# A two-layer perceiver block: gate logits from raw rows, group statistics per batch, and a first fill split by batch

## What was changed

Four things change. The copy of the context that comes first is loaded by batch and not by feature half; ScalarE evacuates the first text projection and makes two of the eight strided context copies that GpSimd made; the tanh of the first step is taken in two halves. The routers transpose the raw rows, multiply them with the gate, and put mean and deviation in afterwards; ScalarE makes the normed rows; the memory matmuls of the first router move behind its row numbers. The group norm takes its statistics per batch with the batch-norm instruction, out of PSUM, merges them with two accumulated matmuls, applies scale and shift straight from PSUM (three of four quarters on ScalarE, one on VectorE), and both statistics matmuls of half 1 stand ahead of the output projection of half 0. The expert loop is written out for eight experts where it looped twice over four, with the first counts read earlier; a multiplication by `hn_w` moves ahead of the deviation that it needed.

```diff
-            for q in range(NQ):
+            for b in range(2):
+                sp.dma_start(ctxT[:, :, b], ctx_cols[:, :, b]).then_inc(sem(f"ctx{b}_in"), 16)
+            sp.dma_start(x[:, 1:], x_rows[:, 1:]).then_inc(sem("x_in"), 16)
+            for q in range(1, NQ):
...
             # ScalarE, ahead of the first tanh
+            act.wait_ge(sem("txt_mm"), 2)
+            act.activation(txs[:, 0].rearrange("p k t -> p (k t)"), bank[TB[0][1]][:], ACT.Copy)\
+               .then_inc(sem("txs0_ready"), 1)
             act.wait_ge(sem("tr_ready"), 1)
             for kt in range(KT):
                 act.activation(lnT[:, kt, P:TOK], bank[kt][:, P:TOK], ACT.Copy).then_inc(sem(f"lnT{kt}_ready"), 1)
+            for k in range(KT):
+                ins = act.activation(*phases(0, k), ACT.Copy)
+            ins.then_inc(sem("phase0_ready"), 1)
...
-            for n in range(NQ * PAIRS):
+            act.wait_ge(sem("h_first"), 1)
+            act.activation(pairs_h[0][:, 0], pairs_h[0][:, 0], ACT.Tanh)
+            act.wait_ge(sem("h_dve"), 1)
+            act.wait_ge(sem("h_pool"), 1)
+            act.activation(pairs_h[0][:, 1], pairs_h[0][:, 1], ACT.Tanh).then_inc(sem("h_tanh"), 1)
+            for n in range(1, NQ * PAIRS):
...
             # TensorE, the router
-                warm(8, 5)
-                if l == 0: (memory matmuls, ln_transpose)
+                warm(8, 4)
+                for q in range(NQ):
+                    pe.wait_ge(sem("xr_ready"), NQ * l + q + 1)
+                    for kt in range(KT):
+                        ins = pe.transpose(bank[kt][:, q * P:(q + 1) * P], x[:, q, kt * P:(kt + 1) * P], ident)
...
-                        ins = pe.matmul(bank[7][32 * q:32 * q + 32, 384:384 + P], g[:, kt, :],
-                                        lnT[:, kt, q * P:(q + 1) * P], ...)
-                pe.wait_ge(sem("lgT_ready"), l + 1)
-                pe.transpose(bank[5][:, 0:P], lgT[:], ident).then_inc(sem("lg_tr"), 1)
+                        ins = pe.matmul(bank[5][:, q * E:(q + 1) * E], lnT[:, kt, q * P:(q + 1) * P], g[:, kt, 0:E], ...)
...
             # VectorE, the router
-                layer_norm(k, n, None, meanwhile)
+                for q in range(NQ):
+                    dve.wait_ge(sem("xr_ready"), NQ * l + q + 1)
+                    ins = dve.bn_stats(bn[:, q, :], x[:, q, :])
...
                 lnT_half(kt_)
+                link(dve.tensor_tensor(lgm[:], bc(mv[:, :, 0], 2, E), bc(gsum[:, l, :], 1, NQ), ALU.mult))
...
+                link(dve.tensor_tensor(lgm[:], lg_ps, lgm[:], ALU.subtract))
+                link(dve.tensor_tensor(lg[:], lgm[:], bc(rstd[:], 2, E), ALU.mult))
...
             # TensorE, end of the second attention
-            group_mean(2)
+            group_sums(1)
+            group_spread(1)
             out_proj(1, 0, R("ro", KT, D))
-            group_mean(3)
             out_proj(1, 1, R("ro", KT, D))
...
             # VectorE, the group norm
-                link(dve.tensor_tensor(o3(k), o3(k), bc(mean, 2, S), ALU.subtract))
-                link(dve.tensor_tensor(sq, o3(k), o3(k), ALU.mult))
-                dve.tensor_reduce(gstat[:, k, :], sq, AX_X, ALU.add).then_inc(sem("gsum_ready"), 1)
+                for b2 in range(2):
+                    for q in range(NQ):
+                        ins = dve.bn_stats(gst[:, k, 2 * q + b2, :], bank[RB[k][b2]][:, q * S:(q + 1) * S])
...
             # every engine's expert loop
-            with eng.Fori(0, 2) as half:
-                counts = [tile_counts(eng, half * SLOTS)]
-                for s in range(SLOTS):
+            counts = [known or tile_counts(eng, 0)]
+            for e in range(E):
```

More of the change, by code:

```diff
@@ L289, in tile_counts, with all_tiles, ahead @@
         def tile_counts(eng, e):
-            return (eng.value_load(meta[0:1, 0, bass.ds(e, 1)], min_val=1, max_val=4),
-                    eng.value_load(meta[0:1, 1, bass.ds(e, 1)], min_val=0, max_val=NT_MAX - 1))
-        def all_tiles(eng, tile):
-            with eng.Fori(0, 2) as half:
-                counts = [tile_counts(eng, half * SLOTS)]
-                for s in range(SLOTS):
[L300 to L305, removed]
+            return (eng.value_load(meta[0:1, 0, e:e + 1], min_val=1, max_val=4),
+                    eng.value_load(meta[0:1, 1, e:e + 1], min_val=0, max_val=NT_MAX - 1))
+        def all_tiles(eng, tile, known=None):
+            counts = [known or tile_counts(eng, 0)]
+            for e in range(E):
+                def ahead():
+                    if e + 1 < E:
+                        counts.append(tile_counts(eng, e + 1))
+                nt, first = counts[e]
+                with eng.Fori(0, nt) as t:
+                    tile(e, first + t, ahead)
         @block.sync
@@ L335, in _, with load_row @@
                 sp.wait_ge(sem(f"meta{l}"), 1)
+                known = tile_counts(sp, 0)
                 sp.wait_ge(sem(f"scattered{l}"), 16 * 2 * NQ)
-                def load_row(s, half, n, ahead):
+                def load_row(e, n, ahead):
                     sp.wait_ge(sem(f"row_used{l}"), n + 1)
@@ L475, in lnT_half, with ffn_loop, tile @@
                 act.activation(lnT[:, 0, :], bank[0][:], ACT.Copy).then_inc(sem("lnT0_ready"), 1)
[L477 to L482, removed]
+            def ffn_loop(l, tile_body, known):
+                def tile(e, n, ahead):
+                    tile_body(e % SLOTS, n, ahead)
+                all_tiles(act, tile, known)
             for part, cols in (("a", slice(0, 4 + P + KT * D)), ("b", slice(4 + P + KT * D, W_N))):
@@ L495, in _ @@
                 act.activation(lnT[:, kt, P:TOK], bank[kt][:, P:TOK], ACT.Copy).then_inc(sem(f"lnT{kt}_ready"), 1)
+            act.wait_ge(sem("pool_const"), 3)
+            for b in range(2):
+                act.wait_ge(sem(f"ctx{b}_in"), 16)
+            for k in range(KT):
+                ins = act.activation(*phases(0, k), ACT.Copy)
+            ins.then_inc(sem("phase0_ready"), 1)
             def exp_scores(q):
@@ L645, in _ @@
                     act.activation(vz_v[:, :, c, c, :], v_ps[:, :, c, :], ACT.Copy).then_inc(sem("vz_ready"), 1)
+            for k in range(KT):
+                act.wait_ge(sem("gsh_ready"), k + 1)
+                for b2 in range(k, 2):
+                    for q in range(NQ):
+                        b = 2 * q + b2
+                        ins = act.activation(oT[:, k, b * S:(b + 1) * S], bank[RB[k][b2]][:, q * S:(q + 1) * S],
+                                             ACT.Identity, bias=gsh[:, k, b:b + 1], scale=gsc[:, k, b:b + 1])
+                ins.then_inc(sem("oT_odd1"), 1)
             lnT_half(4)
+            rows_norm(1, 5)
             act.wait_ge(sem("gd_ready"), 2)
             act.activation(ge[:], gd[:], ACT.Exp).then_inc(sem("ge_ready"), 1)
+            act.wait_ge(sem("meta1"), 1)
+            known1 = tile_counts(act, 0)
             last_evac(1)
@@ L772, in _ @@
                                                V(w)[0:S, kt * P:(kt + 1) * P], ident[0:S, 0:S])
+                    pe.wait_ge(sem("c_in"), 16)
+                    for l in range(2):
+                        for kt in range(KT):
+                            ins = pe.matmul(bank[1][:, 2 * KT * S + l * E:2 * KT * S + (l + 1) * E], C("ones"),
+                                            V(f"gw{l}", KT, 32)[:, kt, 0:E], start=(kt == 0), stop=(kt == KT - 1))
                     ins.then_inc(sem("gate_tr"), 1)
@@ L901, in _ @@
                     scores0(i + 3)
+                if i == 2 * NQ - 1:
+                    pe.wait_ge(sem("mem_norm"), 1)
+                    pe.wait_ge(sem("sc_shift"), 6)
+                    for h in range(2):
+                        ins = pe.transpose(bank[5][:, h * P:(h + 1) * P],
+                                           mpr[:, 4 * h:4 * h + 4, :].rearrange("p b n -> p (b n)"), ident)
+                    ins.then_inc(sem("mp_tr"), 1)
                 turn0(i)
@@ L906, in _ @@
             values0(2 * NQ - 1)
[L909 to L914, removed]
             out_proj(0, 1, V("wo", KT, D))
             def route(l, k, n):
-                warm(8, 5)
[L920 to L927, removed]
+                warm(8, 4)
+                for q in range(NQ):
+                    pe.wait_ge(sem("xr_ready"), NQ * l + q + 1)
+                    for kt in range(KT):
+                        ins = pe.transpose(bank[kt][:, q * P:(q + 1) * P], x[:, q, kt * P:(kt + 1) * P], ident)
+                ins.then_inc(sem("tr_ready"), 1)
                 for half in ("lnT0_ready", "lnT1_ready"):
@@ L950, in route @@
                 ins.then_inc(sem("pos_mm"), 1)
-                warm(12, 4)
+                if l == 0:
+                    pe.wait_ge(sem("qv_ready"), 2)
+                    for q in range(NQ):
+                        ins = pe.matmul(bank[MB[q // 2]][:, (q % 2) * D:(q % 2 + 1) * D], ptm[:, q, :],
+                                        qv[:, q // 2, :], start=True, stop=True)
```

(67 more changed lines are left out.)

217 lines of the change are left out of this document (122 added, 95 removed).

## What the kernel has to compute

```python
x = x + L0_xattn(layernorm(x), ctx)     # additive attention: tanh over every (row, ctx row) pair, 8*64*256*256 values
x = x + L0_attn(layernorm(x))           # 16 heads, softmax within blocks of 64
x = x + L0_ffn(layernorm(x))            # 8 experts, top 2
x = x + L1_xattn(ctx, layernorm(x))     # memory from ctx windows; h = rmsnorm(h + rmsnorm(memory)*mn_w)*hn_w
x = x + L1_attn(layernorm(x))           # 16 heads, decay mask, then a group norm, then Wout
x = x + L1_ffn(layernorm(x))            # 8 experts, top 2, exact gelu

# additive attention, per batch
h = tanh(txt_proj[:, None] + feat_proj[:, :, None] + b);  rho = h @ w

# routing, in both ffn blocks
logits = layernorm(x) @ gate_w (+ gate_b)
topv, topi = top_k(logits, 2);  probs = softmax(topv)

# group norm of L1_attn: one mean and variance for each batch of 64 columns and head of 16 features
mean = mean(c, axis=(2, 3));  var = var(c, axis=(2, 3))      # c: batch, head, 16, columns
c = (c - mean) / sqrt(var + eps) * gn_weight + gn_bias
```

## The kernel as it stood

| | before |
|---|---|
| median of 3 runs | 632.05 us (631.61 to 632.61) |
| profiled execution, its own time | 633.2 us |
| its span | 631.4 us |
| TensorE / VectorE / ScalarE / GpSimd busy | 82% / 57% / 50% / 40% of the span |
| mean granted TensorE clock | 0.946 |

### Its profile

One profiled execution on the slowest core, in us unless ns is written; L12 is line 12 of the kernel. 1 busy time (PEld: TensorE's weight loads), 2 busy tenths in 40 slices (PEclk: granted clock), 3 DMA queues, 4 the chain that ended last, 5 costly groups with the idle time before them and its releaser, 6 DMA issues.

```text
span 631.4 us, 12710 instructions
## 1 busy us (share of the span) xinstructions
PE 515.9 (82%) x4812; PEld 389.0 (62%) x4813; DVE 357.0 (57%) x639; ACT 313.8 (50%) x312; POOL 255.6 (40%) x164
## 2 busy tenths in 40 slices
PE   7678868878896588897778999994796688999994
PEld 6344444444453255545678998993644477998993
DVE  4997779769977973776643342445666450110114
ACT  1899999999999996344210102110120103234230
POOL 2999778759767961123080000015201131000004
PEclk9899989989998999999899999998798669999999
DMA  8400100010009902903225437368000014644113
GB/s 315 206 2 2 67 1 2 3 67 1 1 17 365 352 3 83 434 11 133 112 83 210 166 130 305 141 230 304 17 2 3 0 43 149 227 178 173 42 42 100
DMA packets 24812, 74.45 MB, mean 118 GB/s; under 512 B 1984, under 2 KB 19392, under 8 KB 21952
## 3 DMA queue, kind: packets, MB, share of 16 engines
q0 software_dynamic: 3840, 44.13, 18.5%
q1 hardware_dynamic: 17184, 25.97, 11.9%
q10 hardware_dynamic: 3744, 3.74, 1.7%
HBM read 57.57 MB, written 16.25 MB: 117 GB/s over the span
## 4 chain that ended last, share of the span: by engine, by line
PE 46%; POOL 18%; DVE 12%; issue 10%; ACT 9%; DMA 4%; SPq 1%; ACTq 0%; POOLq 0%; DVEq 0%
PE bank L1011 9%; POOL arena_a L383 7%; POOL arena_s L383 6%; PE bank L1027 5%; PE bank L1047 5%; PE bank L1035 5%; ACT arena_a L507 5%; PE bank L755 4%; ACT arena_s L507 3%; DVE arena_s L1255 3%; PE bank L707 2%; PE bank L673 2%; PE bank L884 2%; POOL expert_rows L414 1%; DMA arena_b<-expert_out,rid 1%
## 5 line engine op out<-in xcount | busy, mean ns | idle before, releaser
L507 ACT ACTIVATE arena_a<-arena_a 128x4096 f32<-128x4096 f32 x32 | 113.9, 3603 | 2.5 <-POOL arena_a L383 2.4
L507 ACT ACTIVATE arena_s<-arena_s 128x4096 f32<-128x4096 f32 x32 | 114.2, 3603 | 0.1
L1255 DVE TENSOR_TENSOR arena_s<-bank,arena_c 128x2048 f32<-128x2048 f32 x64 | 91.5, 1483 | 21.2 <-PE bank L755 21.2
L755 PE MATMUL bank<-arena_a,wz 128*32 128x256 f32 x1024 | 68.5, 416 | 39.4 <-ACT arena_a L507 25.7
L1255 DVE TENSOR_TENSOR arena_a<-bank,arena_c 128x2048 f32<-128x2048 f32 x64 | 91.3, 1482 | 14.1 <-PE bank L755 14.1
L383 POOL TENSOR_TENSOR arena_s<-arena_b,arena_c 128x1536 f32<-128x1536 f32 x32 | 88.1, 2760 | 22.8 <-PE bank L755 22.8
L383 POOL TENSOR_TENSOR arena_a<-arena_b,arena_c 128x1536 f32<-128x1536 f32 x32 | 87.9, 2761 | 19.9 <-PE bank L755 16.8
L1429 DVE COPY arena_c<-bank 128x256 f32<-128x256 f32 x26 | 11.0, 425 | 121.0 <-PE bank L990 119.5
L755 PEld LDWEIGHTS bank<-arena_a,wz 128*32 128x32 f32 x1024 | 35.1, 119 | 71.4 <-ACT arena_a L507 31.9
L361 POOL TENSOR_TENSOR token<-mhalf 128x1 f32<-128x1 f32 x14 | 2.7, 190 | 173.0 <-DVE arena_c L1442 125.9
L755 PE MATMUL bank<-arena_s,wz 128*32 128x256 f32 x1024 | 60.8, 381 | 13.2 <-ACT arena_s L507 13.2
(11 more groups left out here) (245 smaller groups left out, 820.7 us busy)
## 6 DMA issues: line engine op xcount, KB each, us to landing
arena_s<-e_in POOLq DMA_DIRECT2D x4, 2694.0 KB, 10.9
arena_a<-e_in POOLq DMA_DIRECT2D x4, 2694.0 KB, 9.7
arena_s<-e_in POOLq DMA_DIRECT2D x4, 2180.0 KB, 9.0
arena_a<-e_in POOLq DMA_DIRECT2D x4, 2180.0 KB, 8.5
expert_rows<-zeros SPq DMA_DIRECT2D x2, 2560.0 KB, 15.9
expert_out<-zeros SPq DMA_DIRECT2D x2, 2560.0 KB, 19.7
arena_c<-ws_in SPq DMA_DIRECT2D x4, 1024.0 KB, 6.0
expert_out<-arena_c ACTq DMA_DIRECT2D x24, 128.0 KB, 1.7
```

The source lines that it names most:

```text
L507: act.activation(hj, hj, ACT.Tanh).then_inc(sem("h_tanh"), 1)
L755: ins = pe.matmul(bank[0][32 * g:32 * g + 32, 0:T], wz[:, k, 31 - j:63 - j], pairs_h[n % AHEAD][:, g // 2, 2 * u + g % 2, k, :], start=(j ...
L1255: ins = dve.tensor_tensor(h[:, b2, xs], bc(text, 1, nx), bc(features(p, jj, b2, xs, slice(0, KT)), 3, T), ALU.add)
```

## Timing with the edit

Change in run time: -2.8%.

The changed kernel took 614.94 us (median of 4 runs, 614.43 to 615.36) against 632.33 us (631.61 to 633.18) for the kernel before in the same session: a ratio of 0.9724, 95% interval 0.9707 to 0.9741, or 17.4 us less. The profiled execution was timed at 615.17 us and its span is 613.4 us, 18.0 less than before.

The account below looks back on a forecast made before the run. It took short dependent steps and the fill of a ScalarE-bound stage to set the time; 1.0 + 4.5 + 1.3 + 5.4 + 2.2 = 14.4 us, less 0.9 us, gave 618.5 us, range 613.5 to 624.

Parts of the forecast that it names:

- the group norm: Second layer: with both small matmuls of half 1 before half 0's output projection, the last projection starts 5.4 us earlier, near 488.
- the fill: Start of the stage that ScalarE bounds: the first tanh starts earlier, near 16.8 instead of 17.96, taken as 1.0 us.
- the first router: Memory matmuls, normed-row wait and logits' turn leave the path; top 2 starts near 305.8 instead of 310.32; 4.5 us.
- the second router: Second layer: gains only 2.2 us by the same sum, as fillers (2.8 us) hold the transposes.
- the memory norm: Second layer: multiplication ahead of the deviation takes one pass of 1.43 us off, entered in the sum as 1.3 us.
- The loop: Written-out expert loop: 0.9 us taken back from the gain for cold code there and clock changes together.
- The feared way to a slower time: Expert loops: instructions fetched anew, 1 us at each of 16 experts, and scatter, not logits, times tiles; ends at 634 us.

## Looking back

### Why the prediction held, and which terms were off

**What made the time.** The change took 17.4 us off (614.94 against 632.33 us, ratio 0.9724, interval 0.9707 to 0.9741) where 13.5 were forecast, inside the stated range of 613.5 to 624. The main cause is the group norm of the second attention, 6.3 us, then the two routers with 4.1 and 3.2 us to their top 2, then the expert loops with 1.3 and 2.0 us and the early counts with 1.7. The total came near partly by luck: the fill and the first router gave less than forecast, and the group norm, the second router and the loops gave more.

**The group norm: forecast 5.4 us, measured 6.3.** The stretch from the memory norm to the second router fell from 47.93 to 41.65 us. The mechanism was as forecast: TensorE's program had put a projection of 3.8 us between two merges of half 1's statistics, and the last projection waited for the second (3.49 us until 493.40; now both run as one block of 5.25 us). With that order restored and the new statistics kept, the stretch was 48.22 us; with the new order and the old statistics, 45.12. Neither does it by itself: the old statistics' squares end too late for a merge that stands first, and the new statistics end early for nothing if the merge stands last. The forecast spoke of the order and did not see that it hung on the shorter statistics. The size is good to about a microsecond: four variants with the changed group norm took 41.7 to 43.0 us for the stretch.

**The first router: forecast 4.5 us, measured 4.1 up to the top 2 and 3.1 up to the row numbers.** The forecast gave two reasons, the memory matmuls that leave the path and the logits that need neither normed rows nor a turn, and both hold; its terms add up to 305.65 us for the top 2 and not to its 305.8, and the top 2 started at 305.90. With the 2.9 us of memory matmuls put back ahead of the transposes only 1.4 us were lost (7.15 against 5.78 us from statistics to top 2), since VectorE's statistics run beside them; the rest, 2.8 us, is by remainder that of not waiting for normed rows and of logits that need no turn, which were not taken apart. The gate matmuls took 2.29 us and not the 1.1 of the sum: each of the 16, with eight columns to stream, needs 128 x 128 weights loaded, the loads alone were busy for 2.22 us, and the granted clock was 0.80 there (1.92 us in the second router at 1.00). Behind the top 2, 1.0 us was lost again, from there to the row numbers (6.03 us against 5.01): the eight matmuls of the row numbers took 1.85 us at a granted clock of 0.50, where they had taken 1.04 at 1.00.

**The second router: forecast 2.2 us, measured 3.2 up to the top 2.** The fillers were sized as the old profile shows them, where the stretch from statistics to top 2 was granted 0.70. TensorE had stood still for 3.49 us ahead of the last projection then, and for 1.05 us now; the stretch was granted 1.00, and sixteen fillers took 1.95 us and not 2.81. So the clock gave here what it took behind the first router's top 2. A shorter chain does not have the higher clock for certain: a variant with the same second router got 0.85 and took 5.74 us for the stretch instead of 5.23.

**The memory norm: forecast 1.3 us, measured 1.4.** One pass of four operations is gone (1.67 us from the reciprocal root to the sum of rows, where two passes took 3.1). Ahead of it 0.7 us were lost that were not in the forecast: from the last store of the first experts to the memory's stage it took 11.7 us and not 11.05, because the gathered rows landed 8.0 us after their first transfer was issued and not 7.3. Three kernels with the loop rolled on all its engines took 11.0 us for this (the kernel before among them); of the five with it written out on TensorE, VectorE and SyncE four took 11.7 to 11.8 and one 11.4; why the rows landed later stays open.

**The first fill: forecast 1.0 us, measured 0.2, which is nothing beside the scatter.** The end of the first stage lay at 252.7 us in the changed kernel and at 252.9 in the kernel before, but at 251.9 in a variant of the latter with the same fill, and at 251.5 to 252.6 in four variants of the former. The term failed in two sizes. A strided copy of 512 elements took 1.03 us on ScalarE, not 0.55, and the remaining rows of `x` landed at 10.09 us instead of 9.12. That landing lay between 9.10 and 10.10 in six executions that issue it alike, so the half microsecond around it is chance, and whether the new order of the context adds to it stays open. With the copies given back to GpSimd the first tanh started 2.5 us earlier, and the rest of the stage grew by 1.3 us, since GpSimd then set the pace (3.7 us a step against ScalarE's 3.5). On either engine the copies cost about what the earlier start brings.

**The loop: forecast a loss of 0.9 us together with the clock, measured a gain.** This is the step of the prediction that failed. It feared cold code. Inside the loops the written-out code shows one gap of 0.31 us, in the first experts' fifth interval between stores; whether the 0.7 us behind the first experts belong to it is open. What it removes is larger: in a variant with the loop rolled again (two passes over four slots, on every engine but GpSimd) the stages took 1.3 and 1.9 us more, the old lengths to 0.1 us. In the second layer that is ScalarE: with the loop rolled on ScalarE alone, 1.7 us came back, and the first stage stayed as it was. Rolled, a table load of 1.28 us runs in the tiles of slot 0, three times in each stage, and TensorE's down projection waited for the activations behind it; written out, it runs in the first tile only. That the load is placed so because the table state at the head of a loop is not known is a reading of this, not shown. How much of the 1.7 us is the load and how much ScalarE's count reads was not separated. The Trainium skill, "ScalarE: Activation LUTs", section "What ACT_TABLE_LOAD costs", gives about 1283 ns for the load, the same for every set, and about 1380 ns more for a drain at every switch to another set. The trace agrees on the load (1.28 us); the first activation starts 0.02 us behind it, so no drain follows it here.

**The early counts were not in the sum.** SyncE now reads the first expert's two counts while the scatter is under way: the first scattered row is fetched 12.9 us after the row numbers, and 14.3 to 14.7 us after them with the counts read afterwards. That is 1.7 us in the first layer. In the second it is hidden in this profile, where the time from the row numbers to the third store even grew by 0.9 us, because the last scatter took 4.57 us to land and TensorE's clock fell in the wait; it took 2.4 to 2.9 us in the seven other kernels, and the cause of the one late landing stays open.

**The feared way to a slower time** had instruction fetches at 1 us for each of 16 experts and the scatter as the pace. Inside the loops fetches of that size show nowhere: the stores of the changed kernel follow each other at 9.41 and 7.25 us almost throughout. The second half is true and harmless: the scattered row does end last ahead of the second tile, but the scatter itself starts earlier by what the logits gain.

**What is left open.** With the loop rolled again the kernel took about 10 us more in the median, of which its trace, taken in its fastest execution, has 7.0; the stages and entries explain 6.4, and what the other executions lost has no trace. The granted clock moves such sums: the second tile of the second experts took 10.7 to 11.3 us in three kernels where its first 32 matmuls took 6.4 to 6.6 us, most of them at a granted clock of 0.50, and 7.7 to 8.6 in the other five, where they took 3.8 to 4.3, whatever the loop. How often each kernel meets that was not measured. What of the loop's gain in the first layer is TensorE's, VectorE's or SyncE's was not separated either.

### What to carry to other kernels

On a chain of short steps, look at the order of the engine that does the merging: a long independent matmul placed between two small merges can cost its whole length (3.8 us here), but moving it pays in full only if the statistics end early enough, so the two have to be changed together and judged together. In a loop with run-time counts, ScalarE's table load and the count reads are part of the body: look in the trace for loads that run in every tile, try the loop written out, and read the first counts while a transfer is still under way. Small work moved to the engine that bounds a stage has to be sized by that engine's own rows, strides included.

### What the runs showed of the hardware

TensorE's clock moved the time of single traces by as much as some of the edits did. The block attention, the same code in the changed kernel and its variants, took 47.4 us at a granted clock of 1.00 and 50.15 us at 0.93, in different kernels. After the wait for the scattered row the clock fell in the changed kernel for about 3 us, and in the variant with the second merge put back behind the first projection for almost twice as long; windows of 3 us, first of the changed kernel, then of the other:

```profile
513.00:516.00 3.00, 3.00 (x12) 2.39 (x11) 0.85 (x2) 0.00 (x0) 0.19 (x1) 0.51 0.15 44
516.00:519.00 3.00, 3.00 (x29) 3.00 (x28) 0.00 (x0) 1.66 (x6) 0.60 (x1) 1.00 0.76 189
```

```profile
523.00:526.00 3.00, 3.00 (x16) 3.00 (x15) 0.00 (x0) 0.63 (x2) 0.29 (x1) 0.50 0.85 218
526.00:529.00 3.00, 3.00 (x19) 3.00 (x18) 0.00 (x0) 1.25 (x4) 0.00 (x0) 0.60 0.99 424
529.00:532.00 3.00, 3.00 (x18) 2.62 (x17) 0.03 (x1) 0.63 (x2) 0.00 (x0) 1.00 0.34 145
```

0.50 is the lower level, 1.2 GHz, and 1.00 the upper, 2.4 GHz; the same busy 3.00 us hold 29 matmuls at the upper and 16 at the lower, nearly all of one form (128x128). In the kernel before, TensorE waited 1.4 us there and kept 1.00; in the changed one it had waited 4.6 us. In all, the clock fell there in the five kernels that had waited 1.9 to 4.6 us, and kept 1.00 in the one that had waited 0.24. A ScalarE copy with strides took 1.03 us for 128 x 512 elements from one on-chip buffer to another, where the evacuation of as many from PSUM took 0.60.
